# Attention with a gated scan and eight experts in one kernel: weight split on another engine, an earlier plan of the expert tiles

### Which function is being tuned?

```python
def attn(x, Wq, Wk, Wv, Wo, norm_w):
    q = silu(x @ Wq.T); f = sigmoid(x @ Wk.T)
    log_f = log_sigmoid(f); k = 1.0 - f; v = x @ Wv.T
    # per head, over the tokens t:
    #   S = exp(log_f[t])[:, None] * S + k[t][:, None] * v[t][None, :]
    #   out[t] = q[t] @ S
    return rmsnorm(out, norm_w) @ Wo.T

def ffn(x, gate_w, dense_1_w, dense_1_b, dense_2_w, dense_2_b):
    weights, sel = top_k(x @ gate_w, k=2); weights = softmax(weights)
    h = swiglu(einsum('ecd,td->tec', dense_1_w, x) + dense_1_b)
    y = einsum('edf,tef->ted', dense_2_w, h) + dense_2_b
    return sum over the two selected experts of weights * y

x = x + attn(layernorm(x), ...)
x = x + ffn(layernorm(x), ...)
```

### What does the change do?

- The split of the projection weights into high and low halves moves from ScalarE (a scaling and a copy) and VectorE (a subtraction) to VectorE alone (two instructions).
- TensorE transposes the normalised x chunk by chunk, each as soon as it is ready.
- The decay projection of the second sequence runs one place sooner, ahead of the first sequence's keys, and VectorE forms the low half of that sequence's x ahead of the first sequence's reciprocals.
- The early plan moves from the bridge into the period before it, where the counts hold five sequences rather than six; the loads of early tiles 0 and 1 are issued in that period too, those of 2 and 3 in the next.
- In the bridge, TensorE forms the ranks of the sequence before the last behind the first up projection, and transposes tile 6 ahead of the last down projection there; VectorE takes some low columns sooner.

The diff, without blocks that only change place (marked "..."):

```diff
+KNOWN = 5
...
                 sp.wait_ge(S["early_done"], AHEAD)
                 for i in range(2):
-                    sp.wait_ge(disp[i], 16 * 2 * C * (NSEQ - 2) // 2)
+                    sp.wait_ge(disp[i], 16 * 2 * C * ((KNOWN + 1 - i) // 2))
...
                 if c == NSEQ - 1:
-                    early_rows(range(4))
+                    early_rows(range(2, 4))
                 if 0 <= c:
                     wait_apart(sp, ("x2_ready", b.upto(C)))
                     sp.dma_start(out_v[:, bass.ds(b.n * C, C)], xr[:]).then_inc(S["x2_out"], 16)
                 weights(1)
+                if c == NSEQ - 2:
+                    early_rows(range(2))
...
             def transposed_x(b):
                 wait(pe, "xT_ready", b.upto(2, 0))
-                wait(pe, "xn_ready", b.upto(C))
-                for k in range(KD):
-                    for c in range(C):
+                for c in range(C):
+                    wait(pe, "xn_ready", b.upto(C, c + 1))
+                    for k in range(KD):
                         mm = pe.transpose(bank(k)[:, chunk(c)], xs[:, b.par, c, k * P:(k + 1) * P], ident)
...
# TensorE, one(j, c)
-                if p:
+                if p and c != 0:
                     project_heads(a, 1, "kp_done")
...
                 if n:
                     transposed_x(a1)
+                if c == -1:
+                    project_heads(a1, 1, "kp_done")
                 if p:
                     for h in range(NH):
                         keys(a, h)
...
# TensorE, bridge
                 mixed(b)
-                ranks(z)
                 tile_transposed(early[1])
                 up(early[0], expert(early[0]))
+                ranks(z)
                 tile_transposed(early[2])
...
                     up(early[c], expert(early[c]))
+                    if c + 1 == EARLY:
+                        pe.wait_ge(S["plan_done"], PLAN)
+                        tile_transposed(early[EARLY])
                     down(early[c - 1], expert(early[c - 1]))
-                pe.wait_ge(S["plan_done"], PLAN)
-                tile_transposed(early[EARLY])
...
# ScalarE
-            act.wait_ge(S["wq_in"], 16)
-            act.activation(wq_stage, wq_stage, ACT.Copy, scale=SW).then_inc(S["split_high"], 1)
-            act.wait_ge(S["split_high"], 1)
-            act.activation(wp[:, 0].rearrange("p q k d -> p (q k d)"), wq_stage, ACT.Copy).then_inc(S["split_high"], 1)
...
# VectorE, one(j, c)
                     scaled_queries(a)
+                    if c == -1:
+                        low_half(a1)
                     inverse_decays(a, 0)
...
                     stats2(b)
+                if c == NSEQ - 2:
+                    early_plan()
                 if r:
                     route_b(z)
-                if n:
+                if n and c != -1:
                     low_half(a1)
...
# VectorE, setup
             one(0, -3)
-            dve.wait_ge(S["split_high"], 2)
-            dve.tensor_tensor(wp[:, 1].rearrange("p q k d -> p (q k d)"), wq_stage, wp[:, 0].rearrange("p q k d -> p (q k d)"),
-                              ALU.subtract).then_inc(S["split_low"], 1)
+            wp_high, wp_low = (wp[:, a].rearrange("p q k d -> p (q k d)") for a in range(2))
+            dve.wait_ge(S["wq_in"], 16)
+            dve.tensor_scalar(wp_high, wq_stage, SW, None, ALU.mult).then_inc(S["split_high"], 1)
+            dve.wait_ge(S["split_high"], 1)
+            dve.scalar_tensor_tensor(out=wp_low, in0=wq_stage, scalar=SW, in1=wp_high, op0=ALU.mult, op1=ALU.subtract)\
+                .then_inc(S["split_low"], 1)
             one(0, -2)
...
# VectorE, bridge
                 states(b)
-                early_plan()
                 low_weights(b, 0)
...
                 results(early[1])
+                columns_low(early[4])
                 final_plan()
-                for c in range(3, EARLY):
-                    if c + 1 < EARLY:
-                        columns_low(early[c + 1])
-                    hidden(early[c])
-                    results(early[c - 1])
+                hidden(early[3])
+                results(early[2])
+                columns_low(early[5])
+                hidden(early[4])
+                results(early[3])
+                hidden(early[5])
                 columns_low(early[EARLY])
+                results(early[4])
...
# GpSimd, bridge
                 pool.wait_ge(S["early_done"], AHEAD)
-                pool.wait_ge(S["x2_out"], 16 * (NSEQ - 2))
+                pool.wait_ge(S["x2_out"], 16 * KNOWN)
```

More of the change, by code:

```diff
@@ L964, in stats2 @@
                 row_stats(b, xr, st2, mv2, "ln2_stats", "ln2_mv")
-            def one(j, c):
-                t, n, p, m, r = stages(c)
-                a2, a1, a, b, z = (Seq(j, c + 3 - q) for q in range(5))
-                if m:
-                    states(b)
[L971 to L978, removed]
-                if p:
-                    inverse_decays(a, 1)
-                if m:
-                    low_weights(b, 0)
-                if r:
-                    route_a(z)
[L985 to L989, removed]
-                if n:
-                    low_half(a1)
-                if p:
-                    masks(a)
-                if m:
-                    low_weights(b, 2)
-                if t:
-                    stats1(a2)
@@ L1000, in _ @@
-            step, k = chain("setup", None, 0)
-            step(dve.memset(resets[:], 0.0), hold=False)
-            step(dve.memset(at[HALF:P, :, :, 0:HALF], 0.0), hold=False)
-            step(dve.memset(ones2[:], SW), hold=False)
-            step(dve.memset(starts(dd), 0.0))
-            one(0, -3)
-            dve.wait_ge(S["split_high"], 2)
-            dve.tensor_tensor(wp[:, 1].rearrange("p q k d -> p (q k d)"), wq_stage, wp[:, 0].rearrange("p q k d -> p (q k d)"),
-                              ALU.subtract).then_inc(S["split_low"], 1)
@@ L1009, in _ @@
-            one(0, -2)
-            dve.wait_ge(S["const_in"], 32)
-            dve.wait_ge(S["small_in"], 64)
-            dve.wait_ge(S["wo_in"], 32)
-            step(dve.tensor_copy(cnt[:], const("base")), hold=False)
-            for h in range(NH):
-                step(dve.tensor_scalar(wos[:, h], wos[:, h], nws[:, h:h + 1], None, ALU.mult), hold=False)
-            b1v = b1s[:].rearrange("p (e g j) -> p e g j", g=2, j=FJ)
-            step(dve.tensor_scalar(b1v[:, :, 0], b1v[:, :, 0], ALPHA, None, ALU.mult), hold=False)
@@ L1018, in _ @@
-            step(dve.tensor_scalar(b1v[:, :, 1], b1v[:, :, 1], 1.0, SH / ALPHA, ALU.add, ALU.mult), hold=False)
-            b2v = flat(vv)[0:2, :]
-            step(dve.tensor_scalar(b2v, b2v, SH, None, ALU.mult))
-            step(dve.tensor_copy(b2s[:], b2v))
-            step(dve.scalar_tensor_tensor(out=b2s[:], in0=b2s[:], scalar=cfs[0:2, CF["low"][0]:CF["low"][1]], in1=b2v,
-                                          op0=ALU.mult, op1=ALU.add), hold=False)
-            low = const("tile")[:, 0:NT - NW]
@@ L1026, in _ @@
-            step(dve.tensor_scalar(pair[:, 0], low, 0.5, None, ALU.mult), hold=False)
-            step(dve.tensor_scalar(blocks_i[:, 0:NT - NW], low, 1.0, None, ALU.add))
-            step(dve.tensor_scalar(blocks_i[:, 0:NT - NW], blocks_i[:, 0:NT - NW], 1, None, ALU.logical_shift_right))
-            step(dve.tensor_copy(pair[:, 1], blocks_i[:, 0:NT - NW]), hold=False)
-            assert k[0] == SETUP
-            iterations(dve, one, -1)
             def early_plan():
@@ L1058, in early_plan, with one @@
                 assert k[0] == AHEAD
+            def one(j, c):
+                t, n, p, m, r = stages(c)
+                a2, a1, a, b, z = (Seq(j, c + 3 - q) for q in range(5))
+                if m:
+                    states(b)
+                if p:
+                    scan(a)
+                    queries(a)
+                    middles(a)
+                    scaled_queries(a)
+                    if c == -1:
+                        low_half(a1)
+                    inverse_decays(a, 0)
+                if m:
+                    mean_square(b)
+                if p:
+                    inverse_decays(a, 1)
+                if m:
+                    low_weights(b, 0)
+                if r:
+                    route_a(z)
+                if m:
+                    residual(b)
+                    stats2(b)
+                if c == NSEQ - 2:
+                    early_plan()
+                if r:
+                    route_b(z)
+                if n and c != -1:
+                    low_half(a1)
+                if p:
+                    masks(a)
+                if m:
+                    low_weights(b, 2)
+                if t:
+                    stats1(a2)
@@ new lines, in _ @@
+            step, k = chain("setup", None, 0)
+            step(dve.memset(resets[:], 0.0), hold=False)
+            step(dve.memset(at[HALF:P, :, :, 0:HALF], 0.0), hold=False)
+            step(dve.memset(ones2[:], SW), hold=False)
+            step(dve.memset(starts(dd), 0.0))
```

(29 more changed lines are left out.)

### What did one profiled run look like?

One profiled execution on the slowest core, in us unless ns is written; L12 is line 12 of the kernel. 1 busy time (PEld: TensorE's weight loads), 2 busy tenths in 40 slices (PEclk: granted clock), 3 DMA queues, 4 the chain that ended last, 5 costly groups with the idle time before them and its releaser, 6 DMA issues.

```text
span 631.8 us, 15261 instructions
## 1 busy us (share of the span) xinstructions
PE 553.4 (88%) x4441; PEld 451.1 (71%) x4442; DVE 426.6 (68%) x833; ACT 304.2 (48%) x631; POOL 397.2 (63%) x493
## 2 busy tenths in 40 slices
PE   0668898988999896598898999999999999999882
PEld 0246685867777785587786888888888888887661
DVE  3788898989899998365855556555665566556331
ACT  3427557475757564173542444444444544443440
POOL 1312435766758686456885777877787777777542
PEclk9869989799989899688998999999999999999997
DMA  7200516162534253522565233433344333424221
GB/s 252 87 2 0 161 41 215 63 220 92 198 116 152 83 168 118 183 87 86 159 130 84 45 61 50 67 61 62 48 65 67 59 56 53 59 42 55 41 24 19
DMA packets 43052, 57.31 MB, mean 91 GB/s; under 512 B 4226, under 2 KB 37506, under 8 KB 43010
## 3 DMA queue, kind: packets, MB, share of 16 engines
q1 hardware_dynamic: 29716, 38.96, 20.3%
q0 software_dynamic: 13296, 17.83, 17.1%
HBM read 32.10 MB, written 24.68 MB: 90 GB/s over the span
## 4 chain that ended last, share of the span: by engine, by line
PE 59%; DVE 21%; issue 7%; POOL 5%; DMA 3%; ACT 3%; POOLq 0%; DVEq 0%; SPq 0%; ACTq 0%
PE ps L581 31%; PE ps L595 14%; DVE ff L872 5%; PE ps L405 4%; DVE st L827 3%; PE ps L568 2%; PE ps L591 2%; POOL wes L1217 2%; PE ps L483 2%; DVE xr L954 1%; DVE ff L840 1%; POOL dispatched_rows L1201 1%; DVE qt L867 1%; POOL pw L1190 1%; DVE wes L945 1%
## 5 line engine op out<-in xcount | busy, mean ns | idle before, releaser
L581 PE MATMUL ps<-xT,wes 128*128 128x256 f16 (+1 forms) x1872 | 203.1, 265 | 4.3 <-DVE xT L1109 2.3
L581 PEld LDWEIGHTS ps<-xT,wes 128*128 x1872 | 173.6, 98 | 29.1 <-issue 6.7
L1276 POOL DMA_INDIRECT out<-vv,toks x71 | 118.3, 1666 | 76.8 <-DVE vv L1131 55.4
L1201 POOL DMA_INDIRECT dispatched_rows<-rows,dest x64 | 75.8, 1184 | 18.8 <-issue 18.8
L768 ACT ACTIVATE xT<-ps 128x512 f16<-128x512 f32 (+1 forms) x39 | 21.7, 558 | 113.4 <-PE ps L568 110.6
L776 ACT ACTIVATE kk<-ps,b1s 128x256 f32<-128x256 f32 (+1 forms) x80 | 36.2, 453 | 48.1 <-PE ps L581 44.4
L1117 DVE TENSOR_SCALAR ff<-ff 128x1024 f32<-128x1024 f32 (+1 forms) x20 | 12.8, 642 | 68.6 <-ACT ff L778 68.6
L405 PE MATMUL ps<-xT,wp 128*128 128x512 f16 x192 | 49.1, 410 | 11.0 <-ACT kk L722 5.9
L1117 DVE TENSOR_SCALAR at<-at 128x1024 f32<-128x1024 f32 (+1 forms) x19 | 12.8, 674 | 62.8 <-ACT at L778 62.8
L595 PE MATMUL ps<-wes,ots 128*128 x432 | 54.9, 278 | 0.0
L776 ACT ACTIVATE qq<-ps,b1s 128x256 f32<-128x256 f32 (+1 forms) x76 | 34.8, 458 | 39.5 <-PE ps L581 38.4
(11 more groups left out here) (168 smaller groups left out, 1119.8 us busy)
## 6 DMA issues: line engine op xcount, KB each, us to landing
wst<-we SPq DMA_DIRECT2D x24, 512.0 KB, 3.8
qt<-dispatched_rows SPq DMA_DIRECT2D x32, 260.0 KB, 2.8
xs<-x SPq DMA_DIRECT2D x8, 512.0 KB, 4.7
xr<-x SPq DMA_DIRECT2D x8, 512.0 KB, 5.6
out<-xr SPq DMA_DIRECT2D x8, 512.0 KB, 3.9
dispatched_rows<-pads SPq DMA_DIRECT2D x9, 260.0 KB, 3.7
out<-vv,toks POOLq DMA_INDIRECT x71, 3.9
dispatched_rows<-rows,dest POOLq DMA_INDIRECT x64, 3.5
```

The source lines that it names most:

```text
L581: mm = pe.matmul(bank(j)[:, g * RT:g * RT + i.rows], lhs, xTm(i)[:, 2 * c + k, :], start=n == 0, stop=n == len(terms) - 1)
L1201: pool.indirect_dma_start(rows_dram, bass.IndirectOffsetOnAxis(ap=dest[:, z.par, i, c_:c_ + 1], axis=0), rows_i[:, z.par, c_, :], None).th ...
L1276: pool.indirect_dma_start(out, bass.IndirectOffsetOnAxis(ap=toks[:, z.slot, s:s + 1], axis=0), y_of(z)[:, s], None, compute_op=ALU.add).th ...
```

### How long did it take before?

| what | value |
|---|---|
| median of 3 runs | 634.12 us (633.97 to 635.25) |
| the profiled execution | 633.61 us, span 631.8 us |
| TensorE (PE) busy over the span | 553.4 us (88%) |
| VectorE (DVE) | 426.6 us (68%) |
| ScalarE (ACT) | 304.2 us (48%) |
| GpSimd (POOL) | 397.2 us (63%) |
| 45 to 245 us (periods of the scan), 200 us | PE 181.4, DVE 184.0, ACT 124.0, POOL 119.1 us busy; granted clock 0.93 |
| 245 to 260 us, 15 us | PE 10.9, DVE 9.5 us busy; granted clock 0.95 |
| 260 to 275 us, 15 us | PE 7.4, DVE 4.2 us busy; granted clock 0.60 |
| 360 to 600 us (expert tiles), 240 us | PE 236.7, DVE 137.6, ACT 104.8, POOL 181.4 us busy; granted clock 1.00 |

### What did the forecast say?

Chains of waits, not a full engine, were taken to bind: first weights and x to TensorE, and the bridge from attention to experts. Gains of 4.3 + 6.8 + 2.9 = 14.0 us gave 620.1 us, range 616.0 to 625.5 us.

### Faster or slower?

Run time went down by 1.5%.

The changed kernel takes 624.61 us (median of 4 runs, 619.07 to 627.60) against 634.05 us (632.98 to 635.25): 9.4 us less, ratio 0.985 with an interval of 0.982 to 0.988. The profiled execution took 623.71 us; its span is 621.9 us, 9.9 us shorter than before.

What follows compares the result with a forecast made beforehand.

Steps and rivals of the forecast that it cites:

- the three places: The start (4.3 us), the bridge (6.8 us net) and the turning of tile six with the final plan (2.9 us).
- the sum of 14.0 us: Whole kernel: 4.3 + 6.8 + 2.9 us gained, from 634.1 to 620.1 us.
- Early loads: Bridge: loads needing five sequences land before TensorE asks; 7.6 + 2.3 us off, 3.1 us back, net 6.8 us.
- 3.1 us back: Period before the bridge: the moved plan, from 252.38 to 255.46 us, costs this where VectorE sets the end.
- That the output projection would be fast for want of the pause ahead of it: Bridge: without TensorE's wait for early rows, the output projection need not take 5.36 us, against 3.65 a period earlier.
- Start: Until the periods of the scan begin: split on VectorE, transposes by chunk and moved decay projection; 4.3 us gained.
- Normalising was to begin 3.0 us sooner: Start: ScalarE, freed of weight splits of 1.49 and 1.48 us, can normalise x about 3.0 us sooner.
- The transposes behind each chunk: Start: transposing x behind each normalised chunk hides about 1.4 us more.
- Second decay projection: Start: some 4 us of TensorE work fills a 4.6 us wait for divided keys; reciprocals held up about 2.5 us.
- That the start's gain would last: Scan periods: VectorE is 92% busy there, so the 4.3 us gained at the start should last.
- Order around the final plan: Bridge: turning tile six before a down projection removes a 2.3 us wait, and about 0.6 us around the final plan.
- the path to 639.7 us: Slower case, chance 0.03: early rows still land late, VectorE's additions of 3.1 and 2.5 us stay exposed, nothing won.

### Why was the prediction right, and which terms were off?

**Outcome.** Forecast were 620.1 us within 616.0 to 625.5, and faster; measured were 624.6 us. The direction and the three places were right, the sum of 14.0 us was too large: 9.4 us by the medians, 9.9 us by the profiled executions.

**The main cause is the bridge.** With everything at the start put back and only the early plan and the bridge's order changed, the kernel took 625.44 us against 633.7: ratio 0.987 (0.985 to 0.989), against 0.985 (0.982 to 0.988) for the whole change. In the traces of the kernel before and the changed one the 9.9 us divide into 1.5 us by the second layer norm of the seventh sequence, 4.05 us from there to the first early up projection (32.27 to 28.22 us), 0.33 us lost over the next three tiles, and 4.5 us from the fourth to the eighth tile (41.95 to 37.45 us). The 0.33 us are no real loss: the ranks, 0.35 us of TensorE work, now stand behind the first up projection, and the 4.05 us hold what that saves ahead of it. How the bridge's gain divides is read from single traces; with the plan alone or the order alone put back, the median rose by 1.0 and 2.3 us, within the scatter of the runs.

**Early loads: right; the price of the plan: too low.** Forecast: a wait of 7.6 us for the first early rows goes, 1.7 us of slow matmuls go with it and more (2.3 us in all), and 3.1 us come back for the plan's new place; 6.8 us net. The wait did go, and the output projection behind it went from 5.36 to 3.62 us. But the stretch from the seventh sequence's statistics to the first early up projection won 4.05 us only. The plan lengthened VectorE's path by 4.6 us, because its last instruction, on 6 columns, took 2.08 us instead of 0.22 beside a GpSimd subtraction; TensorE waited 5.9 us for the places of the routed rows, which VectorE works out behind the plan (1.2 us before), and then ran at its lower level, 0.50 of the clock, for the state and output products. By the product that scores the experts for the router this had cost 7.1 us (20.36 us after the statistics, instead of 13.22). With the plan behind VectorE's state updates, and only its counts taken where the plan stood, it was 13.22 us again, the whole stretch shrank to 24.42 us and the kernel took 619.73 us. With the plan and its loads put back alone the stretch was 33.12 us. The step that failed is "3.1 us back": a chain's length at a place where VectorE is idle was taken for its price at a place where GpSimd works beside it and TensorE waits behind it.

That the output projection would be fast for want of the pause ahead of it came true, but the reason is not shown: with the plan behind the state updates there was no such pause either, and the projection took 6.13 us, at a clock of 0.56. So the 1.7 us of that term came, as far as these runs tell, by luck.

**Start: mis-sized, 4.3 us forecast, 1.5 us left at the bridge.** The 4.3 us are not the sum of the terms that the prediction names: 3.0 us by the split, 1.4 us by the transposes and a projection of 4 us held up by 2.5 make 5.9 us. Normalising was to begin 3.0 us sooner; it began 0.76 us sooner (12.16 to 11.40 us). The split on VectorE ran while GpSimd formed the scale, and GpSimd's power and product took 1.72 and 1.73 us. Held back until GpSimd was through, the split left them at 1.05 and 0.20 us and the first projection began at 14.84 us instead of 16.69. By the Trainium skill, page "SBUF — State Buffer", section "Who interferes with whom", VectorE and GpSimd share a pair of ports, which a VectorE `tensor_scalar` in a two-port mode and one with two SBUF inputs can contend for, and of two instructions that contend the one that issues first has them for its whole length while the other is blocked. The product of 1.73 us beside a subtraction of 1.76 us fits that, and so do the plan's 2.08 us beside GpSimd's 2.12. The power does not: it began 0.72 us ahead of VectorE's split and was lengthened all the same, from 1.05 to 1.72 us, while the split kept its 0.96 us; there the measurement decides.

The transposes behind each chunk were sized well: from the start of normalising to the high half 2.86 us instead of 4.18, 1.3 us against 1.4 forecast.

**Second decay projection: the forecast delay came, a gain of its own is not shown.** The prediction let this projection fill TensorE's wait for the divided keys, and held VectorE's reciprocals up by 2.5 us for it. They were held up: they wait from 32.1 to 34.44 us for the low half of x. TensorE's waits for the keys fell from 5.2 us (4.6 and 0.6) to 1.8 us, but ahead of the projection it now waits 2.5 us for that low half. With this part alone put back, the first period was 0.7 us shorter (25.23 against 25.93 us from scan to scan) and the kernel took 622.02 us. The chain of waits of the first period runs through VectorE's reciprocals (6.48 us of it), so a wait of TensorE filled at VectorE's cost did not shorten it. The second period was 1.5 us longer with this part put back (28.10 against 26.64 us), by one value projection of 4.45 us against 2.78; but with this part in place and VectorE's split held back, that same projection took 5.20 us, so its speed can't be put down to this part.

**That the start's gain would last: wrong.** Scans 3 to 8 ran 3.1 us ahead in the changed kernel, of which 1.45 us came between the second and third scan, by that fast value projection; but in the period before the bridge the value projection took 4.99 us instead of 4.45 and a reduction of 16 one-column matmuls 3.02 instead of 1.93, at a clock of 0.69 from 230 to 240 us; 1.5 us were left. With VectorE's split held back until GpSimd was through, the first scan came 1.85 us sooner still and the kernel took 624.02 us, no better: by the third scan that lead was gone, most of it by the value projection of 5.20 us.

**Order around the final plan: 2.9 us forecast, 4.5 us in the two traces, and the terms the other way round.** Forecast: a wait of 2.3 us for low columns ahead of the seventh tile goes, and 0.6 us around the final plan. Put back alone, the order cost 2.4 us from the fourth to the eighth tile, but the wait had only fallen from 2.34 to 1.56 us, 0.78 us; the other 1.65 us lie between the fourth and the fifth tile (8.93 us, and 10.58 with the old order), where VectorE now takes low columns ahead of the final plan. That these two sizes come near 2.9 us is luck. Of the rest of the 4.5 us, 1.74 us are one up projection that ran slowly in the profiled execution of the kernel before (7.15 us at a clock of 0.79) and not with the old order put back; so the old order alone does not bring it.

**Slower:** the path to 639.7 us needed the early rows to land late; they did not, and TensorE has no wait for them.

**Open:** what sets the moments at which TensorE's clock falls. The four runs of the changed kernel have spans of 617.2, 621.9, 623.7 and 625.8 us at mean clocks of 0.956, 0.951, 0.943 and 0.940, so it goes with the scatter of 8 us; no run here isolates it.

### What carries over to other kernels?

Price a chain of small instructions at the place where it will stand: what runs on GpSimd beside it, and who waits behind it. Where a plan needs an early state of a counter, take a snapshot there (one instruction) and do the rest where the engine idles; here that was worth 3.8 us in the trace. An engine's wait filled at the cost of the engine that sets the period did not shorten that period here, and small gains far from the end were lost again where TensorE ran at its lower clock: compare steps between fixed instructions, over more than one period, and not only medians.

### What did the runs show of the hardware?

- An instruction of 4 to 6 columns on VectorE or GpSimd can take as long as a large instruction of the other engine beside it: 1.73 us instead of 0.20 for GpSimd's product, 2.08 instead of 0.22 for the last step of VectorE's plan. The latter took 2.07 or 2.08 us in all five traces with the plan at that place. GpSimd's power had begun 0.72 us ahead of VectorE's split and was lengthened all the same, from 1.05 to 1.72 us.
- TensorE's clock fell to its lower level with no long wait right ahead of it: with the plan behind the states it was busy for all of the 5 us from 251 to 256 us, at 1.00, and at 0.56 in the next 6 us, which made the output projection two thirds longer (6.13 against 3.62 us).
